# Cross-attention with a gated expert layer: weight sums, their transfers and the tail of the kernel reordered

### What is the reference?

```python
kv = concatenate([context, layernorm(x)], axis=1)        # 8 x 461 x 1024
q, k, v = layernorm(x) @ Wq, kv @ Wk, kv @ Wv            # 32 query heads, 8 key heads of 128
q, k = rms_norm(q, q_norm_w), rms_norm(k, k_norm_w)
probs = softmax(q k^T / sqrt(128))
x = x + tanh(g_xattn) * ((probs @ v) @ Wo)
f = layernorm(x)
probs = softmax(f @ router_w.T + router_b); topv, topi = top_k(probs, 2)
w = zeros(N, 8) with topv / sum(topv) at topi
out = ((f @ A^T) * w) @ Bm * 0.5
x = x + tanh(g_ffn) * out
```

### Which lines change?

The first eight weight sums run before the first `unit_rms`, with their loads issued at the start of the query stage. From unit 2 on one sum runs in each unit, behind a wait for the unit's first `nm` and ahead of the scalings; six more run behind the scalings of units 2, 4, 6, 42, 46 and 50. `rq` is made for two batches at a time, behind the scalings of odd units. The early sums of attention tiles run in units 8, 10 to 38, and not in units 35 to 50. x for the residuals has four buffers instead of two.

In the tail the residuals of batches 4 to 7 are done by halves of 512 columns, with banks of their own. The last half chunk goes accumulator by accumulator, and each is added when it is ready. `norm` is on ScalarE, with a bias of -mean * rstd that GpSimd makes. The sum of the two exponentials comes with the exponential, and the division by it moved into the product that makes `hw`.

```diff
-WT_AT = {}
-for _n in range(4 * WT_STEPS):
-    WT_AT.setdefault(max(-1, (_n - 4) * 6 // 7), []).append(_n)
-WT_DONE = {n: next(u for u in WT_AT if 4 * n + 3 in WT_AT[u]) for n in range(WT_STEPS)}
-S3_AT = 34
+WT_FIRST = 2
+WT_TIMES = sorted([(u, 0) for u in range(2, 52)] + [(u, 1) for u in (2, 4, 6, 42, 46, 50)])
+WT_AT = {t: 4 * WT_FIRST + n for n, t in enumerate(WT_TIMES)}
+WT_DONE = {n: WT_TIMES[4 * (n - WT_FIRST) + 3][0] for n in range(WT_FIRST, WT_STEPS)}
 S3_STEPS = GQ * TB
+S3_AT = {B + 2 * n: n for n in range(S3_STEPS)}
...
-        xr = at("xr", RAW, [P, 2, D])
+        xr = (at("xr0", RAW, [P, D]), at("xr1", RAW + 4 * KB, [P, D]), at("xr2", AOP + 10496, [P, D]),
+              at("xr3", TMP + 24 * KB, [P, D]))
...
-        def out_bank(t):
-            return 0 if t in (TB + 1, TB + 3) else 4
+        def out_bank(t, half):
+            return ((4, 0), (5, 1), (4, 5), (0, 1))[t - TB][half] if t >= TB else 4 + half
+        def halves_to(t, half):
+            return 1 + ((0, 0), (1, 0), (2, 0), (0, 1), (1, 1), (2, 1), (3, 0), (3, 1)).index((t - TB, half))
...
-                if n == AHEAD - 2:
+                if n == 0:
                     load_t(0)
                     load_t(1)
+                if n == AHEAD - 1:
+                    store_t(0)
+                    store_t(1)
             for u in range(UNITS):
                 load_heads(u + AHEAD)
                 if 1 <= u < UNITS - 1:
                     load_kT(u + 1)
-                for n in range(WT_STEPS):
+                if u < 2:
+                    load_t(u + 2)
+                for n in range(WT_FIRST, WT_STEPS):
                     if u == WT_DONE[n] + 1:
                         store_t(n)
                     if u == WT_DONE[n] + 2 and n + 2 < WT_STEPS:
                         load_t(n + 2)
-                if 0 <= u - S3_AT - 2 < S3_STEPS:
-                    store_s3(u - S3_AT - 2)
-                if 0 <= u - S3_AT < S3_STEPS:
-                    load_s3(u - S3_AT)
+                if u - 1 in S3_AT:
+                    store_s3(S3_AT[u - 1])
+                if u + 1 in S3_AT:
+                    load_s3(S3_AT[u + 1])
...
-                c = slice(R * b, R * (b + TB))
-                pool.tensor_tensor(rq[0:NQ, g, c], ms[0:NQ, c], mhalf[0:NQ, 0:R * TB], ALU.pow).then_inc(rq_done, 1)
+                c = slice(R * b, R * (b + 2))
+                pool.tensor_tensor(rq[0:NQ, g, c], ms[0:NQ, c], mhalf[0:NQ, 0:2 * R], ALU.pow).then_inc(rq_done, 1)
...
+            for i in range(4 * WT_FIRST):
+                weight_sum(i)
             unit_rms(0)
-            for i in WT_AT[-1]:
-                weight_sum(i)
             for u in range(UNITS):
-                if u % TB == TB - 1 and u + 1 < UNITS:
-                    unit_rms(u + 1)
+                if (u, 0) in WT_AT:
+                    pool.wait_ge(nm_done, 4 * u + 1)
+                    weight_sum(WT_AT[u, 0])
                 for i in range(R):
                     scale(u, i)
-                for i in WT_AT.get(u, ()):
-                    weight_sum(i)
-                if 0 <= u - S3_AT - 1 < S3_STEPS:
-                    early_sum(u - S3_AT - 1)
+                if (u, 1) in WT_AT:
+                    weight_sum(WT_AT[u, 1])
+                if u in S3_AT:
+                    early_sum(S3_AT[u])
+                if u % 2 == 1 and u + 1 < UNITS:
+                    unit_rms(u + 1)
...
+                pool.tensor_scalar(mv2[0:NQ, t, 2:3], mv[0:NQ, t, 0:1], -1.0, 0.0, ALU.mult, ALU.add).then_inc(mean_done, 1)
+                pool.wait_ge(mean_done, t + 1)
+                pool.wait_ge(rs2_done, t + 1)
+                pool.tensor_tensor(mv2[0:NQ, t, 3:4], mv2[0:NQ, t, 2:3], mv2[0:NQ, t, 1:2], ALU.mult).then_inc(scaled_done, 1)
...
+            def turn_half(t, half):
+                if half == 0:
+                    if t < TB + 2:
+                        pe.wait_ge(x1_done, 2 * TB)
+                    if t == TB:
+                        pe.wait_ge(oT_dve, 16)
+                        pe.wait_ge(mix_done, 4)
+                    if t == TB + 2:
+                        pe.wait_ge(x1_done, 2 * TB + halves_to(TB, 0))
+                    if t == TB + 3:
+                        pe.wait_ge(x1_done, 2 * TB + halves_to(TB, 1))
+                else:
+                    if t == TB + 2:
+                        pe.wait_ge(x1_done, 2 * TB + halves_to(TB + 1, 0))
+                    if t == TB + 3:
+                        pe.wait_ge(x1_done, 2 * TB + halves_to(TB + 1, 1))
+                for n in range(4):
+                    if t == TB and half == 1:
+                        pe.wait_ge(oT_dve, 17 + n)
+                    mm = pe.transpose(ps[out_bank(t, half)][0:NQ, n * P:(n + 1) * P],
+                                      oT_early[:, 4 * half + n, (t - TB) * NQ:(t - TB + 1) * NQ], ident[:])
+                mm.then_inc(t1_done, 1)
+            def last_half(n):
+                m, k = len(CHUNKS) - 1, (len(CHUNKS) - 1) % 2
+                for i in range(2, R):
+                    mm = three(ps[n][:, 0:TW].rearrange("p (b q) -> p b q", b=TB),
+                               wo_hi[:, k, i, n * P:(n + 1) * P], wo_lo[:, k, i, n * P:(n + 1) * P],
+                               at_hi[:, k, :, i * NQ:(i + 1) * NQ], at_lo[:, k, :, i * NQ:(i + 1) * NQ],
+                               False, i == R - 1)
+                mm.then_inc(p3_done, 1)
...
-            for n in range(4 * GQ):
+            a, b, c, d = range(TB, B)
+            for n in range(4 * GQ - 1):
...
+                if n == 4 * GQ - 3:
+                    turn_half(a, 0)
+                    turn_half(b, 0)
+            last_half(0)
+            last_half(1)
+            low_rank(TB - 1)
+            turn_half(c, 0)
+            last_half(2)
+            last_half(3)
+            turn_half(a, 1)
+            turn_h(a - 1)
+            turn_half(b, 1)
+            up(a - 1)
+            turn_half(c, 1)
+            turn_y(a)
+            low_rank(a)
+            turn_half(d, 0)
+            turn_half(d, 1)
+            turn_y(b)
+            low_rank(b)
+            turn_h(a)
+            turn_y(c)
+            up(a)
+            low_rank(c)
+            turn_h(b)
+            turn_y(d)
+            up(b)
+            low_rank(d)
+            turn_h(c)
+            up(c)
+            turn_h(d)
+            up(d)
...
+            def norm(t):
+                act.wait_ge(scaled_done, t + 1)
+                if t >= 2:
+                    act.wait_ge(t2_done, t - 1)
+                act.activation(y[0:NQ, t % 2], x1[0:NQ, t % 4], ACT.Identity, bias=mv2[0:NQ, t, 3:4],
+                               scale=mv2[0:NQ, t, 1:2]).then_inc(y_done, 1)
...
-                act.activation(ex[0:NQ], top[0:NQ, 0:2], ACT.Exp, bias=ntop[0:NQ]).then_inc(ex_done, 1)
+                    act.wait_ge(gate_step, 3 * t)
+                act.activation(ex[0:NQ], top[0:NQ, 0:2], ACT.Exp, bias=ntop[0:NQ], accum_out=exs[0:NQ]).then_inc(ex_done, 1)
...
+                for i, t in FFN_AT.get(n - 2, ()):
+                    if i == 0:
+                        norm(t)
...
-            exps2(TB - 1)
-            turned_h(TB - 1)
             a, b, c, d = range(TB, B)
-            for do, t in ((turned_y, a), (exps2, a), (turned_y, b), (turned_h, a), (turned_y, c), (exps2, b),
-                          (turned_h, b), (turned_y, d), (exps2, c), (turned_h, c), (exps2, d), (turned_h, d)):
+            for do, t in ((exps2, a - 1), (turned_h, a - 1), (norm, a), (turned_y, a), (norm, b), (exps2, a), (turned_y, b),
+                          (norm, c), (turned_h, a), (turned_y, c), (exps2, b), (norm, d), (turned_h, b), (exps2, c),
+                          (turned_y, d), (turned_h, c), (exps2, d), (turned_h, d)):
...
-            def norm(t):
-                dve.wait_ge(rs2_done, t + 1)
-                dve.wait_ge(ag2_done, t + 1)
-                if t >= 2:
-                    dve.wait_ge(t2_done, t - 1)
-                dve.tensor_scalar(y[0:NQ, t % 2], x1[0:NQ, t % 4], mv[0:NQ, t, 0:1], mv2[0:NQ, t, 1:2],
-                                  ALU.subtract, ALU.mult).then_inc(y_done, 1)
+                dve.bn_aggr(mv[0:NQ, t], bn6[0:NQ, t % 4]).then_inc(ag2_done, 1)
+            def residual_half(t, n):
+                dve.wait_ge(t1_done, TB + halves_to(t, n))
+                if n == 0:
+                    dve.wait_ge(xr_in[t % 4], 16 * (t // 4 + 1))
+                    dve.wait_ge(x2_done, 2 * (t - 4) + 2)
+                dve.scalar_tensor_tensor(out=x1[0:NQ, t % 4, n * 512:(n + 1) * 512], in0=ps[out_bank(t, n)][0:NQ, :],
+                                         scalar=gates_t[0:NQ, 0:1], in1=xr[t % 4][0:NQ, n * 512:(n + 1) * 512],
+                                         op0=ALU.mult, op1=ALU.add).then_inc(x1_done, 1)
+                dve.wait_ge(x1_done, 2 * TB + halves_to(t, n))
+                dve.bn_stats(bn6[0:NQ, t % 4, n], x1[0:NQ, t % 4, n * 512:(n + 1) * 512]).then_inc(st2_done, 1)
+                if n == 1:
```

(134 more changed lines are left out.)

### Where does the old version spend its time?

How to read it: one execution, slowest core, us unless ns; L and a number is a source line. 1 busy time by engine, 2 the same in 40 slices (tenths; PEclk the granted TensorE clock), 3 DMA queues, 4 the chain that set the end, 5 groups by cost and what they waited for, 6 DMA issues and landing times.

```text
span 1713.8 us, 26112 instructions
## 1 busy us (share of the span) xinstructions
PE 1665.8 (97%) x9120; PEld 1475.3 (86%) x9120; DVE 1239.6 (72%) x2078; ACT 865.1 (50%) x1647; POOL 873.9 (51%) x668
## 2 busy tenths in 40 slices
PE   7999999999999999999999999999999999999996
PEld 6788888678888869899999999999999889999994
DVE  7788776677777742777777777777776876557767
ACT  5445554454444432555666565665555666443321
POOL 1454444134443320766767667788786445543320
PEclk9999999999999999999999999999999999999998
DMA  5667778636666564456555554666756557676632
GB/s 196 161 181 233 235 210 241 183 108 186 162 184 154 140 239 150 138 159 191 188 156 187 182 179 160 213 217 216 232 181 215 170 205 267 212 275 229 241 116 68
DMA packets 238502, 323.86 MB, mean 189 GB/s; under 512 B 53300, under 2 KB 193396, under 8 KB 233380
## 3 DMA queue, kind: packets, MB, share of 16 engines
q1 hardware_dynamic: 237796, 315.65, 59.8%
q10 hardware_dynamic: 576, 6.55, 0.9%
HBM read 212.18 MB, written 109.97 MB: 188 GB/s over the span
## 4 chain that ended last, share of the span: by engine, by line
PE 70%; DVE 18%; issue 4%; ACT 4%; DMA 2%; POOL 0%; DVEq 0%; SPq 0%; ACTq 0%; POOLq 0%
PE bank L973 21%; PE bank L975 20%; PE bank L974 20%; DVE mx L1923 4%; PE bank L1111 3%; DVE wq_lo L1805 3%; DVE q_lo L1897 3%; PE bank L1078 2%; DVE pT_lo L1917 2%; DMA kT_d<-kst 1%; PE bank L1007 1%; ACT pr L1539 1%; DVE q_raw L1875 1%; DVE nm L1929 1%; DVE wo_lo L1943 1%
## 5 line engine op out<-in xcount | busy, mean ns | idle before, releaser
L901 POOL TENSOR_SCALAR pr<-pr,rr 100x461 f32<-100x461 f32 x256 | 370.2, 1454 | 231.6 <-DVE rr L1938 231.6
L973 PE MATMUL bank<-w_hi,a_hi 128*128 128x512 f32 (+1 forms) x856 | 340.8, 398 | 11.7 <-DVE a_lo L1713 8.6
L975 PE MATMUL bank<-w_hi,a_lo 128*128 128x512 f32 (+1 forms) x856 | 334.8, 391 | 0.0
L974 PE MATMUL bank<-w_lo,a_hi 128*128 128x512 f32 (+1 forms) x856 | 334.3, 390 | 0.0
L1539 ACT ACTIVATE pr<-bank,nm,rq 100x461 f32<-100x461 f32 x256 | 188.8, 737 | 187.6 <-DVE nm L1929 186.2
L855 POOL TENSOR_TENSOR msk<-ssk,epst 128x4 f32<-128x4 f32 (+1 forms) x60 | 23.5, 391 | 348.5 <-DVE ssk L1744 348.5
L973 PEld LDWEIGHTS bank<-w_hi,a_hi 128*128 128x128 f32 (+1 forms) x856 | 157.8, 184 | 48.8 <-issue 9.7
L1923 DVE TENSOR_REDUCE mx<-bank 100x1 f32<-100x461 f32 x256 | 160.6, 627 | 48.7 <-PE bank L975 47.2
L975 PEld LDWEIGHTS bank<-w_hi,a_lo 128*128 128x128 f32 (+1 forms) x856 | 157.5, 184 | 38.0
L973 PE MATMUL bank<-xT_hi,wq_hi 128*128 128x400 f32 x512 | 188.9, 369 | 0.5 <-issue 0.5
L974 PEld LDWEIGHTS bank<-w_lo,a_hi 128*128 128x128 f32 (+1 forms) x856 | 158.0, 185 | 34.8
(11 more groups left out here) (154 smaller groups left out, 3635.1 us busy)
## 6 DMA issues: line engine op xcount, KB each, us to landing
kT_d<-kst SPq DMA_DIRECT2D x56, 512.0 KB, 5.7
v_d<-vst SPq DMA_DIRECT2D x56, 512.0 KB
kT<-kT_d SPq DMA_DIRECT2D x64, 361.0 KB, 4.5
kvr<-ctxT SPq DMA_DIRECT2D x44, 512.0 KB, 6.2
wq_raw<-Wq SPq DMA_DIRECT2D x32, 512.0 KB, 5.8
tb<-Wo SPq DMA_DIRECT2D x16, 1024.0 KB, 8.3
wt_d<-tb SPq DMA_DIRECT2D x16, 1024.0 KB, 8.0
wo_raw<-wt_d SPq DMA_DIRECT2D x16, 1024.0 KB, 7.4
```

The lines of the kernel that those rows point to most:

```text
L901: pool.tensor_scalar(pr[0:NQ, u % 2, i], pr[0:NQ, u % 2, i], rr[0:NQ, i:i + 1], None, ALU.mult).then_inc(p_done, 1)
L973: pe.matmul(o, lh, rh, start=start, stop=False, skip_group_check=more)
L974: pe.matmul(o, lh, rl, start=False, stop=False, skip_group_check=more)
L975: return pe.matmul(o, ll, rh, start=False, stop=stop, skip_group_check=more)
```

### How long did it take before?

| what | before |
|---|---|
| time, median of 3 (lowest, highest) | 1717.1 us (1715.67, 1717.93) |
| profiled execution, its own time | 1715.65 us |
| its span | 1713.8 us |
| mean granted clock of TensorE | 0.992 |
| TensorE busy | 1665.8 us (97%) |
| VectorE busy | 1239.6 us (72%) |
| ScalarE busy | 865.1 us (50%) |
| GpSimd busy | 873.9 us (51%) |

### What happened to the run time?

Faster: a run takes 1.6% less time than it did.

| what | before | after |
|---|---|---|
| time, median | 1717.24 us (1715.67 to 1717.93) | 1689.53 us (1685.80 to 1692.32) |
| ratio, with 95% interval | | 0.9839 (0.9818 to 0.9859) |
| profiled execution, its own time | 1715.65 us | 1685.8 us |
| its span | 1713.8 us | 1684.0 us |
| TensorE busy | 1665.8 us | 1650.3 us |

What follows compares the result with a forecast made beforehand. The prediction took TensorE to bound the units, and TensorE and VectorE waiting for each other the tail. Units 1 us, their start 3.5 and the tail 7.5 make 12 us: 1717.1 becomes 1705 us, range 1698 to 1712.

Steps and rivals of the forecast that it cites:

- little is to be won there: In the units, TensorE sets the time, busy 94.67 of 95 us; moving GpSimd's weight sums was given 1 us over all units.
- the right mechanism: In the units, sums moved into GpSimd's idle time before the first scaling stand less against VectorE's query splits; 1 us.
- The start of the units: Before the second unit, four sums hold GpSimd 5.24 us and TensorE stands still 2.79 us; running them earlier gains 3.5 of 5.4 us.
- The fall of the clock: At the start of the units, a granted clock of 0.74 over 10 us was counted as 2.6 us lost.
- The tail: In the last 46 us TensorE and VectorE wait for each other; shortening VectorE's path was to bring 7.5 us.
- The term for the norms: In the tail, four norms of 0.80 us leave VectorE's path for ScalarE, 3.2 us.
- 2.0 for accumulators: In the tail, 2.02 us of accumulators leave VectorE's path and run under the last matmuls.
- 4 for halves and gates: In the tail, first halves of three residuals run before the last accumulator, and gates are shorter; estimated at 4 us.
- 1.5 for longer chains: In the tail, a charge of about 1.5 us for two more GpSimd operations before each norm and ScalarE's fuller queue.
- The other side: In the units, a sum ahead of the scalings delays transposes or nm; 0.4 us in 50 units costs 20 us; slower 0.07.

### Why was the prediction right in direction and wrong in size?

**The main cause.** In the units the weight sums of GpSimd stood behind the scalings and so beside VectorE's splits of queries and query weights. There a split of query weights took 2.31 us instead of 1.23, and a split of queries 1.61 instead of 1.10, on average, in every second unit one behind the other. VectorE came late to the low halves of the transposed probabilities, and TensorE's weight loads waited for them, 13.1 us in 42 units; after the change no such wait is left. The change puts 50 of the 64 sums behind the unit's first nm (the column of scaled maxima, on VectorE), where VectorE's longer operations read from PSUM and GpSimd had been idle: units 2 to 51 take 568.7 instead of 582.0 us. With that order alone in the kernel before they took 571.3 us, 10.7 of the 13.3, and the time fell from 1715.9 to 1707.2 us. With only rq (the scale factors from the mean squares, made on GpSimd) halved to two batches they took 580.7 us, 1.3 less. All parts of the change to the units together, with the old tail, took the time to 1699.5 us; the new tail brought the other 10.0.

**The step that failed: "little is to be won there", 1 us for the units.** The prediction read the matmuls' busy time, 94.67 of 95 us in a middle stretch, as the density of TensorE's work. Two units took 23.20 us before and 22.75 after, and 22.74 is what units without any sum take, so 2% of the stretch was open. Two views that were at hand showed it: the waits of the weight loads for the low halves of the probabilities, twice 0.3 us in every second unit, and the distance from one unit's first nm to the next, 10.95 and 12.25 us in turns against 11.37 in units without sums. The prediction did name the right mechanism, that sums stand less against the splits, and gave it 1 us, where units 2 to 51 gained 13.3, 10.7 of them by the order alone.

**The start of the units, 3.5 us forecast, 5.5 measured; the cause was only half right.** The prediction blamed the four sums between the first rq and the first scaling for a wait of TensorE and for the fall of its clock. With these four put back into the new kernel the time was 1688.7 us beside 1689.5, the first two units took 21.1 instead of 20.5, and TensorE waited 0.52 us. With only rq halved to two batches in the old kernel, four sums left where they were, TensorE's wait fell from 2.79 to 1.52 us, its clock did not fall (1.00 instead of 0.74 in that window), and the first two units took 22.8 instead of 26.1 us. So the long rq and the four sums made the wait together, by when the last sum ended. Whether the old kernel without the sums, but with the long rq, would also be free of it was not run. For the last 2.3 us the cause stays open. The fall of the clock was also counted a little small: the next ten microseconds were at 0.92, so by the same estimate it cost some 0.8 us on top of the 2.6 that the prediction took from one window.

**The tail, 7.5 us forecast, 10.6 measured (11.3 behind the projection's last matmul less 0.8 ahead of it).** The prediction's terms (3.2, 2.0 and 4, less 1.5) add up to 7.7, not 7.5, which changes nothing. The term for the norms, 3.2 us, came out in size, and two thirds of that were luck. With the norms of all eight batches back on VectorE the kernel took 3.6 us more, but only 1.35 us of it lie behind the last matmul, where the prediction had all of it. The other 2.5 us lie ahead of it, beside the projection's last chunks: there VectorE's norm and the split behind it held up one sum of GpSimd, 3.76 us instead of 1.05, and TensorE had a wait of 1.9 us behind what depends on it. The term that was too small is the rest: 2.0 for accumulators, 4 for halves and gates, less 1.5 for longer chains, net 4.5 us, where 6.8 us were measured with the norms left on VectorE. Which of its parts was mis-sized stays open, and so does the charge of 1.5 us. The prediction left out the granted clock here: in the tail before, TensorE spent 10.2 us at the lower level, after 3.4 us, and one group of 16 matmuls took 3.95 us at the lower level and 2.02 at the full one. Behind the last matmul VectorE is busy for 24.5 us instead of 33.4, and only 3.2 us of that are norms.

**The other side, 1725 us.** The prediction's danger was that a sum ahead of the scalings delays the transposes. In units 8 to 49 of the new kernel TensorE waits for no scaling: the sum takes 1.3 us, and GpSimd had stood idle there for up to 3.9 us. With the order alone changed there is one such wait of TensorE's weight loads in these units, of 1.4 us.

### What carries over to other kernels?

A stage whose matmuls look busy for 99.7% can hold 2%: compare one round's length with a round that lacks the suspected work, and read the waits of the weight loads, not only those of the matmuls. When two engines touch the same memory, look for the same instruction at two durations and at what runs beside the long one; then move the movable one to where its partner reads from elsewhere. In a tail, let the first parts start before the last product is done: here that and the shorter gates brought 6.8 us, the norms taken off VectorE 3.8. And count both sides of a boundary such as "the last matmul", as work that moves across it looks like a gain on one side.

### What did the runs show of the hardware?

A VectorE difference of two SBUF tensors and a GpSimd operation hold each other up. Before, wq_lo, the split of query weights, took 2.31 us in all 25 cases with a weight sum beside it; before and after it took 1.23 in all cases with only scalings or rq beside it. The split of queries, q_lo, took 1.58 us where a scaling and then a weight sum ran beside it, 1.34 with a scaling and then an early sum, and 0.90 with one scaling alone. VectorE's operations that read one tile from PSUM and one from SBUF did not change: pT_lo took 0.56 us before and 0.56 after, when the sums had moved beside it.

The Trainium skill ("SBUF — State Buffer", Who interferes with whom) describes an exclusive lock on a pair of ports that the two engines share, also for a VectorE operation with two SBUF inputs against a GpSimd operation that reads SBUF; the one that issues first holds it for its whole instruction, and the other blocks. The pair of records at 918.40 and 918.52 us agrees, and so does the rq that took 2.46 us when wq_lo started first. Not all records do. In the kernel without the wait for nm, rq started 0.31 us ahead of wq_lo (936.41 and 936.72 us), and wq_lo took 1.22 us, as in all 25 such cases. After, a scaling of 1.44 us started 0.16 us ahead of q_lo, which was through in 0.90 us (930.10 and 930.26 us). And q_lo was longer beside sums that started behind it. So the two delay each other, but the order of starts in the trace does not always tell which one is delayed.

The granted clock fell to the lower level of 1.2 GHz behind TensorE's wait of 2.79 us at 692.9 us (0.74 over the ten microseconds). With the order changed alone it fell too, behind a wait of 2.63 us at the same place (0.85 in that window). Both times it stayed there for 6.8 us. It stayed at 1.00 behind waits of 1.52, 0.74 and 0.52 us there in three other kernels (rq halved alone, the kernel after, and four sums put back). The matmuls of scores in the kernel before show what it costs: 0.59 us each instead of 0.37.
